# A fused embedding, attention and tower kernel: side turns, softmax scaling and head rearranged

## The chip, the cores and the metric

The kernel runs on one core of a Trainium2 chip. The metric is the device time in microseconds (us). The tables are on the device in one array; ids, weights and features are inputs too.

## The reference

1024 samples have 33 fields each. Every field is one row of 128 numbers from its own table, picked by the sample's id. Cut to what matters:

```python
e = stack([tbl_f[ids[:, f]] for f in range(33)], axis=1)        # 1024 x 33 x 128
row, col = np.triu_indices(33, k=1)                              # 528 pairs of fields
inner = e[:, row] * e[:, col]                                    # 1024 x 528 x 128
fm = relu(einsum('bpd,ad->bpa', inner, attn_W) + attn_b)
scores = einsum('ba,bpa->bp', gnn_feature, fm)
attn = softmax(scores, axis=1)
attn_output = einsum('bp,bpd->bd', attn, inner) * 100.0
h = concatenate([gnn_feature, attn_output, gnn_feature], axis=1)
h = maximum(h @ W_top1 + b_top1, 0); h = maximum(h @ W_top2 + b_top2, 0)
return h @ W_top3
```

## The kernel before

**Tiling.** A set is 4 samples, a block 4 sets (16 samples), a tile 32 sets (128 samples): 256 sets, 64 blocks, 8 tiles. Feature numbers lie on the 128 partitions. For each set VectorE forms all pairwise products, 4 x 528 = 2112 columns, in one instruction: the fields of a sample are stored with their first 16 repeated behind them (33 + 16), so that pairs (i, i + k), k = 1 to 16, are one strided read (`product`, line 338).

**TensorE's turns.** The products of a set are multiplied by the attention weights in two turns of three banks: A(s) for the first 1056 columns, B(s) for the rest. The first 704 columns are multiplied in full fp32 (line 602), the other 1408 in three fp32r passes (lines 592 to 594): ScalarE rounds the product to `high` (`make_high`, line 476), VectorE subtracts to get `low` (`remainder`, line 345). The third chunk of A(s) is the first that needs `low`. Sets 0 and 1 are all fp32. ScalarE empties the banks of each turn with bias and ReLU (`relu`, line 468) into `fm`; the score matmuls C (`score`, line 638) multiply two sets of `fm` by the samples' features and leave 528 scores of each sample on its own partition. Each x, high, low and fm buffer is a ring of three.

**Side turns.** S(m) transposes the gathered fields 0 to 31 of block m + 1 (line 669) into one bank of its turn; ScalarE copies them into `fields` in three pieces, the third of which is field 32 from `last_t` (`copy_side`, lines 487 to 492). In the two other banks the turn forms the final products of block m - 10, softmax weights by embeddings (`final`, line 655), which VectorE multiplies by the fields and sums (`side_sums`, lines 352 and 357). Turns take the two halves of six banks in alternation, in the order of the list `turns`, and `free_slot` makes each wait until the turn two places before it has been emptied. Field 32 of a whole tile is gathered by one transfer (`gather_last`), transposed between A(e + 1) and B(e + 1) of a tile's first pair, and copied by ScalarE (`copy_last`, line 498).

**Order by hand.** Every engine's order is written out in a loop over even sets e; TensorE: side turn (if e is 2 or a multiple of 4), A(e), C for sets e - 2 and e - 1, B(e), A(e + 1), B(e + 1). VectorE: product(e + 2), side sums, product(e + 3), remainder(e + 1), remainder(e + 2). ScalarE: relu B(e - 1), high(e + 1), side copies, relu A(e), high(e + 2), relu B(e), relu A(e + 1).

**Softmax.** At the first pair of the next tile VectorE takes the maximum (line 370), ScalarE the exponential into `weights` (line 523, between high(e + 2) and relu B(e)), VectorE the reciprocal times 100 (lines 379 and 381) and four multiplications into `normed` (line 391), and at the second pair a 32 x 32 transpose (line 396). From the third pair on ScalarE fills the block-diagonal weights `diag` (`diag_pieces`, line 505) that the final products use.

**Head and tail.** SP loads ids and weights, VectorE adds the table offsets to the ids, GpSimd issues one indirect gather for each set, and TensorE warms up with 40 matmuls on the identity (line 677) before it transposes sets 0 to 3 (`transpose_first`'s work stands inline, line 682). Each set of block 0 is copied by ScalarE (line 458) and completed by two VectorE copies (`wrap_first`, lines 309 and 312). In the tail TensorE interleaves tower matmuls (line 726) with the last tile's final products.

## Time and profile before

| | |
|---|---|
| median of three runs | 1255.94 us (1254.12 to 1256.07) |
| the profiled execution's own time | 1254.24 us |
| its span in the profile | 1252.4 us |
| granted TensorE clock, mean | 1.0 |
| TensorE matmuls busy | 1224.8 us |
| VectorE busy | 1110.7 us |
| ScalarE busy | 1010.8 us |
| GpSimd busy | 448.9 us |

How to read it: the spans are those of one profiled execution, which lies 1.8 us under its device time. PE is TensorE's matmuls and PEld its weight loads, DVE is VectorE, ACT ScalarE, POOL GpSimd. In a timeline row stand start, duration, engine, source line, operation, output and inputs, shapes and count; in brackets the idle time before it and what ended it.

### The profile page before, as it was taken

How to read it: one execution, taken by the hardware profiler on the slowest of the kernel's cores; microseconds unless marked ns; L12 is line 12 of the kernel's file. 1: busy time of each engine (PE TensorE's matmuls, PEld its weight loads, DVE VectorE, ACT ScalarE, POOL GpSimd, SP SyncE). 2: the span in 40 equal slices, each digit the busy share in tenths (PEclk: the TensorE clock that was granted, in tenths of full speed). 3: DMA queues.
4: the chain of work that ended last, by engine and by line, in shares of the span. 5: the costliest groups of instructions: out<-in, count | busy, mean ns of one | idle time of the engine just before them, and what ended most of it. 6: DMA issues, size and time to landing. Idle time of an engine off the chain costs nothing.

```text
span 1252.4 us, 22399 instructions
## 1 busy us (share of the span) xinstructions
PE 1224.8 (98%) x9156; PEld 916.1 (73%) x9156; DVE 1110.7 (89%) x726; ACT 1010.8 (81%) x1062; POOL 448.9 (36%) x400
## 2 busy tenths in 40 slices
PE   7999999999999999999999999999999999999999
PEld 6677767777777776777777777777767777677766
DVE  4888899999999999899999999999999999999963
ACT  3788789887898888888888878888888888888762
POOL 7755432323433334332442332532332332331000
PEclk9999999999999999999999999999999999999999
DMA  3100000000000000000000000000000000000000
GB/s 97 26 18 16 14 16 12 18 13 14 18 15 15 18 14 16 18 14 14 18 16 13 18 17 11 20 16 12 18 15 12 19 18 12 16 18 10 1 1 1
DMA packets 10638, 20.79 MB, mean 17 GB/s; under 512 B 5029, under 2 KB 5802, under 8 KB 10538
## 3 DMA queue, kind: packets, MB, share of 16 engines
q0 software_dynamic: 8448, 17.32, 5.5%
q1 hardware_dynamic: 1946, 2.05, 0.6%
q8 instruction: 74, 1.21, 0.4%
q14 instruction: 26, 0.21, 0.1%
q10 hardware_dynamic: 144, 0.00, 0.0%
HBM read 19.34 MB, written 0.00 MB: 15 GB/s over the span
## 4 chain that ended last, share of the span: by engine, by line
PE 84%; DVE 11%; ACT 3%; issue 2%; DVEq 0%; POOL 0%; ACTq 0%; POOLq 0%
PE main_psum L602 21%; PE scores_psum L638 16%; PE main_psum L592 14%; PE main_psum L594 12%; PE main_psum L593 12%; DVE x L338 6%; PE main_psum L655 3%; DVE low L345 3%; PE main_psum L726 2%; PE main_psum L669 2%; ACT fm L468 1%; DVE normed_t L396 1%; ACT high L476 1%; PE main_psum L677 1%; DVE neg_max L370 0%
## 5 line engine op out<-in xcount | busy, mean ns | idle before, releaser
L468 ACT ACTIVATE fm<-main_psum,attn_bias 128x1056 f32<-128x1056 f32 x512 | 584.4, 1142 | 190.7 <-PE main_psum L594 185.6
L338 DVE TENSOR_TENSOR x<-fields 128x2112 f32<-128x2112 f32 (+1 forms) x257 | 602.1, 2346 | 78.5 <-PE main_psum L594 38.8
L242 POOL DMA_INDIRECT emb<-table,index x256 | 375.4, 1466 | 625.5 <-PE main_psum L655 564.5
L592 PE MATMUL main_psum<-high,attn_w_high 128*128 128x352 f32 x1016 | 409.3, 403 | 11.2 <-DVE low L345 10.6
L345 DVE TENSOR_TENSOR low<-x,high 128x1408 fp32r<-128x1408 f32 x254 | 400.7, 1619 | 3.9 <-ACT high L476 3.6
L602 PE MATMUL main_psum<-x,attn_w 128*128 128x352 f32 x1028 | 357.7, 470 | 9.3 <-ACT fm L468 7.5
L476 ACT ACTIVATE high<-x 128x1408 fp32r<-128x1408 f32 x254 | 348.4, 1372 | 4.6 <-DVE x L338 4.6
L594 PE MATMUL main_psum<-low,attn_w_high 128*128 128x352 f32 x1016 | 328.4, 323 | 0.0
L593 PE MATMUL main_psum<-high,attn_w_low 128*128 128x352 f32 x1016 | 327.5, 322 | 0.0
L592 PEld LDWEIGHTS main_psum<-high,attn_w_high 128*128 128x128 f32 x1016 | 191.1, 188 | 105.7 <-ACT fm L468 28.4
L638 PE MATMUL scores_psum<-fm,gnn_col 128*32 128x264 f32 x4096 | 254.4, 389 | 0.0
L602 PEld LDWEIGHTS main_psum<-x,attn_w 128*128 128x128 f32 x1028 | 181.2, 189 | 77.2 <-ACT fm L468 10.1
L593 PEld LDWEIGHTS main_psum<-high,attn_w_low 128*128 128x128 f32 x1016 | 191.5, 188 | 24.6
L638 PEld LDWEIGHTS scores_psum<-fm,gnn_col 128*32 128x32 f32 x4096 | 120.0, 109 | 99.2 <-issue 28.0
L594 PEld LDWEIGHTS main_psum<-low,attn_w_high 128*128 128x128 f32 x1016 | 190.5, 188 | 0.0
L352 DVE TENSOR_TENSOR weighted<-main_psum,fields 128x528 f32<-128x528 f32 x60 | 42.3, 706 | 33.8 <-PE main_psum L655 33.7
L655 PE MATMUL main_psum<-diag,emb 128*128 128x132 f32 x480 | 64.3, 277 | 0.2 <-ACT fm L468 0.2
L655 PEld LDWEIGHTS main_psum<-diag,emb 128*128 128x128 f32 x480 | 58.9, 190 | 2.2 <-issue 1.5
L357 DVE TENSOR_REDUCE attn_out<-weighted 128x16 f32<-128x528 f32 x64 | 45.0, 703 | 2.2
L271 POOL COPY gnn_col<-gnn 128x16 f32<-128x16 f32 x64 | 45.8, 715 | 0.0
L270 POOL MEMSET gnn_col<- 128x16 f32 x62 | 8.9, 143 | 100.3 <-PE scores_psum L638 100.3
L669 PE MATMUL main_psum<-ident,emb 128*128 128x128 f32 x252 | 40.1, 282 | 0.1
(60 smaller groups left out, 330.8 us busy)
## 6 DMA issues: line engine op xcount, KB each, us to landing
emb<-table,index POOLq DMA_INDIRECT x256, 2.9
w<-w_top SPq DMA_DIRECT2D x1, 768.0 KB, 4.5
gnn<-gnn_t SPq DMA_DIRECT2D x1, 512.0 KB, 3.5
w<-w_top SPq DMA_DIRECT2D x1, 512.0 KB, 5.4
weighted<-ids_cols SPq DMA_DIRECT2D x1, 132.0 KB, 2.3
last_emb<-table,index POOLq DMA_INDIRECT x8, 4.1
attn_w<-attn_w_t SPq DMA_DIRECT2D x1, 64.0 KB, 2.0
out<-result SPq DMA_DIRECT2D x4, 0.9 KB
```

Of the source, the lines that this page charges most:

```text
L242: nc.gpsimd.indirect_dma_start(out=emb[:, n % EMB_RING, v, :], out_offset=None, in_=table, in_offset=bass.IndirectOffsetOnAxis(ap=index[:, ...
L338: nc.vector.tensor_tensor(to.rearrange("p (g k i) -> p g k i", g=rows, k=SHIFTS), left, right, ALU.mult).then_inc(product_ready, 1)
L345: nc.vector.tensor_tensor(low[:, s % SPLIT_RING, :], x[:, s % X_RING, PLAIN:2 * HALF], high[:, s % SPLIT_RING, :].bitcast(fp32), ALU.subtr ...
L468: nc.scalar.activation(fm[:, s % FM_RING, HALF * part:HALF * (part + 1)].rearrange("p (c n) -> p c n", c=3), main_psum[:, at:at + 3, 0:CHU ...
L476: nc.scalar.activation(high[:, s % SPLIT_RING, :], x[:, s % X_RING, PLAIN:2 * HALF], ACT.Copy).then_inc(high_made, 1)
L592: nc.tensor.matmul(to, attn_w_high[:, :], h, start=True, stop=False)
L593: nc.tensor.matmul(to, attn_w_low[:, :], h, start=False, stop=False)
L594: return nc.tensor.matmul(to, attn_w_high[:, :], l, start=False, stop=True)
L602: last = nc.tensor.matmul(main_psum[:, at + c, 0:CHUNK], attn_w[:, :], x[:, s % X_RING, CHUNK * c:CHUNK * (c + 1)], start=True, stop=True)
L638: last = nc.tensor.matmul(scores_psum[TSETS * g:TSETS * (g + 1), c, 0:BANKED], gnn_col[:, n % 2, v, g, :], fm[:, s % FM_RING, cols], start ...
L655: last = nc.tensor.matmul(banks[:, v // 2, at:at + MOVING], emb[:, n % EMB_RING, v, :], diag[:, t, :, :].rearrange("p g i -> p (g i)"), st ...
L669: last = nc.tensor.transpose(main_psum[:, at, P * v:P * (v + 1)], emb[:, n % EMB_RING, v, :], ident[:, :])
```

## The change

Six edits:

- The side turn S(m) stands between A(e) and the score matmuls on TensorE. ScalarE does relu A(e) ahead of the side copies.
- VectorE's order is product(e + 2), remainder(e + 1), side sums, maximum, product(e + 3), remainder(e + 2).
- The softmax weights are scaled by four ScalarE instructions (`normalize`): one behind relu A(e + 1) in the tile's first pair, three behind relu A(e) in the second. VectorE keeps the reciprocal. The factor 100 is put into the second part of `w1` once.
- Field 32 of the next tile is transposed in the side turn whose block number is 4 in its tile, behind the field transposes, into free columns of the turn's second bank, and copied by VectorE. Its gather is issued at the third block of the tile before.
- Sets 1 to 3 of block 0 are completed by ScalarE copies; sets 2 and 3 are transposed behind A(0).
- The head warms up with 16 matmuls and two times 4 between transposes; the index addition is split, so that gathers start after 16 columns; remainders 2 and 3 stand in the first pass of the loop.

```diff
-    WARM_UP = 40
+    WARM_UP, WARM_BETWEEN = 16, 4
+    FIRST_INDEX = 16
+    LAST_TURN = 4
...
+        norm_parts = [(normed[:, 0:low_rows, :], square[:, 0:low_rows, 0:KEPT]),
+                      (normed[:, low_rows:KEPT, SHIFTS:KEPT], square[:, low_rows:KEPT, SHIFTS:KEPT]),
+                      (normed[:, low_rows:FIELDS, 0:SHIFTS], square[:, low_rows:FIELDS, FIELDS:WRAPPED]),
+                      (normed[:, KEPT, SHIFTS:KEPT], square[:, SHIFTS:KEPT, KEPT])]
...
         for s in range(SETS):
+            turns.append(("A", s))
             if s == 2:
                 turns.append(("S", 0))
             if s % BSETS == 0 and s > 0:
                 turns.append(("S", s // BSETS))
-            turns += [("A", s), ("B", s)]
+            turns.append(("B", s))
...
-        def last_tile(e):
-            return e // TSETS + 1 if e % TSETS == 0 and e // TSETS + 1 < TILES else None
+        def side_last(m):
+            return m // TBLOCKS + 1 if m % TBLOCKS == LAST_TURN and m // TBLOCKS + 1 < TILES else None
...
-            gather_last(1)
             pool.wait_ge(ident_zeroed, 2)
             pool.wait_ge(gnn_loaded, 16)
+            pool.wait_ge(index_ready, 3)
...
-                if n % TBLOCKS == 2 and T + 2 < TILES:
-                    gather_last(T + 2)
+                if n % TBLOCKS == 2 and T + 1 < TILES:
+                    gather_last(T + 1)
...
-                    dve.wait_ge(first_copied, v + 1)
-                    dve.wait_ge(first_wrapped, 2 * (v + 1))
+                    dve.wait_ge(first_copied, 1 + SIDE_COPIES * v)
+                    dve.wait_ge(first_wrapped, 2)
...
             def side_sums(m):
-                n = side_final(m)
+                n, T, at = side_final(m), side_last(m), slot("S", m)
                 if n is not None:
-                    at = slot("S", m)
                     final(n, main_psum[:, at + 1:at + 3, :])
-            square = weights[:, 0:FIELDS * WRAPPED].rearrange("p (i j) -> p i j", j=WRAPPED)
+                if T is not None:
+                    dve.wait_ge(last_filled, T + 1)
+                    wait(dve, fields_copied, SIDE_COPIES * (TBLOCKS * (T - 1) - 1))
+                    nc.vector.tensor_copy(last_t[:, T % 2, :], main_psum[:, at + 1, 2 * MOVING:2 * MOVING + P]).then_inc(
+                        last_copied, 1)
...
+            def softmax_scale(T):
                 dve.wait_ge(exp_done, T + 1)
-                nc.vector.reciprocal(total[:, 1:2], total[:, 0:1]).then_inc(scale_step, 1)
-                dve.wait_ge(scale_step, 2 * T + 1)
-                nc.vector.tensor_scalar(total[:, 2:3], total[:, 1:2], 100.0, None, ALU.mult).then_inc(scale_step, 1)
-                dve.wait_ge(scale_step, 2 * T + 2)
-                wait(dve, weights_turned, T)
-                scale = total[:, 2:3]
-                low_rows = SHIFTS + 1
-                for to, source in (
-                        (normed[:, 0:low_rows, :], square[:, 0:low_rows, 0:KEPT]),
-                        (normed[:, low_rows:KEPT, SHIFTS:KEPT], square[:, low_rows:KEPT, SHIFTS:KEPT]),
-                        (normed[:, low_rows:FIELDS, 0:SHIFTS], square[:, low_rows:FIELDS, FIELDS:WRAPPED]),
-                        (normed[:, KEPT, SHIFTS:KEPT], square[:, SHIFTS:KEPT, KEPT])):
-                    nc.vector.tensor_scalar(to, source, scale, None, ALU.mult).then_inc(normed_ready, 1)
+                wait(dve, normed_ready, NORM_OPS * T)
+                nc.vector.reciprocal(total[:, 1:2], total[:, 0:1]).then_inc(scale_ready, 1)
...
+            for part in (slice(TILES, TILES + FIRST_INDEX), slice(TILES + FIRST_INDEX, TILES + SETS)):
+                nc.vector.tensor_tensor(index[:, part], ids_raw[:, part],
+                                        base[:, 0:1].to_broadcast([P, part.stop - part.start]), ALU.add).then_inc(
+                                            index_ready, 1)
...
-            wrap_first(0)
+            wrap_first()
             product(0)
-            wrap_first(1)
             product(1)
-            wrap_first(2)
-            wrap_first(3)
             for e in range(0, SETS, 2):
                 T, t = e // TSETS, e % TSETS
                 if e + 2 < SETS:
                     product(e + 2)
-                m = side_before(e)
+                if e > 2:
+                    remainder(e + 1)
+                m = side_within(e)
                 if m is not None:
                     side_sums(m)
+                if t == 0 and T >= 1:
+                    softmax_max(T - 1)
                 if e + 3 < SETS:
                     product(e + 3)
-                if t == 0 and T >= 1:
-                    softmax_max(T - 1)
-                if e + 1 >= WHOLE:
-                    remainder(e + 1)
                 if e + 2 < SETS:
                     remainder(e + 2)
+                if e == 0:
+                    remainder(3)
                 if t == 0 and T >= 1:
-                    softmax_norm(T - 1)
+                    softmax_scale(T - 1)
                 if t == 2 and T >= 1:
                     softmax_turn(T - 1)
                 if e == 2 * BSETS:
                     dve.wait_ge(tower_loaded, 80)
                     nc.vector.tensor_tensor(w1[:, 0, :], w1[:, 0, :], w1[:, 2, :], ALU.add).then_inc(w1_summed, 1)
+                    nc.vector.tensor_scalar(w1[:, 1, :], w1[:, 1, :], 100.0, None, ALU.mult).then_inc(w1_summed, 1)
...
+                if v > 0:
+                    nc.scalar.activation(to[:, :, FIELDS:WRAPPED], source[:, :, 0:SHIFTS], ACT.Copy).then_inc(
+                        first_copied, 1)
+                    act.wait_ge(last_copied, 1)
+                    nc.scalar.activation(to[:, :, KEPT:FIELDS], last_t[:, 0, GROUPS * v:GROUPS * (v + 1)].rearrange(
+                        "p (g o) -> p g o", o=1), ACT.Copy).then_inc(first_copied, 1)
...
+            def normalize(T, part):
+                act.wait_ge(scale_ready, T + 1)
+                wait(act, weights_turned, T)
+                to, source = norm_parts[part]
+                nc.scalar.activation(to, source, ACT.Copy, scale=total[:, 1:2]).then_inc(normed_ready, 1)
...
-            copy_last(0, scores_psum[:, 1, 0:P])
-            for v in range(BSETS):
+            act.wait_ge(last_filled, 1)
+            nc.scalar.activation(last_t[:, 0, :], scores_psum[:, 1, 0:P], ACT.Copy).then_inc(last_copied, 1)
+            for v in range(BSETS - 1):
...
-                m = side_before(e)
+                relu("A", e)
+                if e == 0:
+                    copy_first(BSETS - 1)
+                m = side_within(e)
                 if m is not None:
                     copy_side(m)
-                relu("A", e)
-                if e + 2 < SETS:
+                if t == 2 and T >= 1:
+                    for part in (1, 2, 3):
+                        normalize(T - 1, part)
+                if 0 < e < SETS - 2:
                     make_high(e + 2)
                 if t == 0 and T >= 1:
                     exponentials(T - 1)
                 diag_pieces(e)
                 relu("B", e)
                 relu("A", e + 1)
-                if last_tile(e) is not None:
-                    copy_last(last_tile(e), scores_psum[:, 1, 0:P])
+                if e == 0:
+                    make_high(2)
+                if t == 0 and T >= 1:
+                    normalize(T - 1, 0)
             relu("B", SETS - 1)
             exponentials(TILES - 1)
+            for part in range(NORM_OPS):
+                normalize(TILES - 1, part)
...
+                if side_last(i) is not None:
+                    pe.wait_ge(last_copied, side_last(i) + 1)
...
-                    pe.wait_ge(first_copied, BSETS)
-                    pe.wait_ge(first_wrapped, 2 * BSETS)
+                    pe.wait_ge(first_copied, 1 + SIDE_COPIES * (BSETS - 2))
...
-                if t == 0:
-                    wait(pe, exp_done, T)
-                    pe.wait_ge(last_copied, min(T + 2, TILES))
+                if t == 0 and T > 0:
+                    pe.wait_ge(exp_done, T)
+                elif t == 0:
+                    pe.wait_ge(first_copied, 1 + SIDE_COPIES * (BSETS - 1))
+                    pe.wait_ge(last_copied, 1)
...
+                if side_last(m) is not None:
+                    transpose_last(side_last(m), main_psum[:, at + 1, 2 * MOVING:2 * MOVING + P])
...
+            def warm_up(count):
+                for _ in range(count):
+                    nc.tensor.matmul(main_psum[:, 0, 0:P], ident[:, :], ident[:, :], start=True, stop=True)
+            def transpose_first(v):
                 bank = main_psum[:, 3 + v, :] if v < 3 else scores_psum[:, 0, :]
                 pe.wait_ge(first_gathered[v], 16)
                 nc.tensor.transpose(bank[:, 0:P], emb[:, 0, v, :], ident[:, :]).then_inc(first_filled, 1)
+            pe.wait_ge(ident_made, 1)
+            warm_up(WARM_UP)
+            transpose_last(0, scores_psum[:, 1, 0:P])
+            transpose_first(0)
+            warm_up(WARM_BETWEEN)
+            transpose_first(1)
+            warm_up(WARM_BETWEEN)
             pe.wait_ge(consts_loaded, 32)
             pe.wait_ge(attn_w_split, 2)
             for e in range(0, SETS, 2):
-                m = side_before(e)
+                main_a(e)
+                if e == 0:
+                    transpose_first(2)
+                    transpose_first(3)
+                m = side_within(e)
                 if m is not None:
                     side(m)
-                main_a(e)
                 if e > 0:
                     score(e - 2)
                     score(e - 1)
                 main_b(e)
                 main_a(e + 1)
-                if last_tile(e) is not None:
-                    wait(pe, exp_done, e // TSETS)
-                    transpose_last(last_tile(e), scores_psum[:, 1, 0:P])
                 main_b(e + 1)
             side(BLOCKS)
```

## Rows read from the trace of the kernel before

**Rows 1.** The page: busy time of each engine; the chain that ended last, by engine.
```profile
PE 1224.8 (98%) x9156; PEld 916.1 (73%) x9156; DVE 1110.7 (89%) x726; ACT 1010.8 (81%) x1062; POOL 448.9 (36%) x400
...
PE 84%; DVE 11%; ACT 3%; issue 2%; DVEq 0%; POOL 0%; ACTq 0%; POOLq 0%
```

**Rows 2.** Timeline of TensorE: first transpose of a side turn; start, duration, engine.
```profile
165.36 0.33 PE L669 MATMUL main_psum<-ident,emb 128*128 128x128 f32 x1
...
240.19 0.27 PE L669 MATMUL main_psum<-ident,emb 128*128 128x128 f32 x1
...
611.74 0.33 PE L669 MATMUL main_psum<-ident,emb 128*128 128x128 f32 x1
...
631.30 0.33 PE L669 MATMUL main_psum<-ident,emb 128*128 128x128 f32 x1
...
687.68 0.38 PE L669 MATMUL main_psum<-ident,emb 128*128 128x128 f32 x2
...
705.98 0.33 PE L669 MATMUL main_psum<-ident,emb 128*128 128x128 f32 x1
```

**Rows 3.** List of waits: who waited for whom: total, times, longest.
```profile
PEld main_psum L592 <- DVE low L345: 23.2, 22, 2.2
```

**Rows 4.** Timeline of a pair with no side turn, from A(e) on.
```profile
715.82 1.45 PE L602 MATMUL main_psum<-x,attn_w 128*128 128x352 f32 x4
...
717.05 1.37 ACT L476 ACTIVATE high<-x 128x1408 fp32r<-128x1408 f32 x1
...
717.85 2.36 DVE L338 TENSOR_TENSOR x<-fields 128x2112 f32<-128x2112 f32 x1 [0.76 <-PE main_psum L594]
...
718.32 1.13 ACT L468 ACTIVATE fm<-main_psum,attn_bias 128x1056 f32<-128x1056 f32 x1
...
719.60 0.19 PEld L592 LDWEIGHTS main_psum<-high,attn_w_high 128*128 128x128 f32 x1 [0.42 <-ACT fm L468]
...
720.12 3.15 DVE L345 TENSOR_TENSOR low<-x,high 128x1408 fp32r<-128x1408 f32 x2
...
721.15 1.05 PE L602 MATMUL main_psum<-x,attn_w 128*128 128x352 f32 x3
```

**Rows 5.** Timeline behind a tile boundary, the block that starts at 611.74.
```profile
618.34 1.24 ACT L523 ACTIVATE weights<-scores_psum,neg_max 128x528 f32<-128x528 f32 x1 [0.78 <-DVE neg_max L373]
...
619.43 1.14 ACT L468 ACTIVATE fm<-main_psum,attn_bias 128x1056 f32<-128x1056 f32 x1
...
620.62 0.43 PE L592 MATMUL main_psum<-high,attn_w_high 128*128 128x352 f32 x1
...
621.69 1.44 DVE L391 TENSOR_SCALAR normed<-weights,total 128x544 f32<-128x544 f32 x4
...
622.39 1.14 ACT L468 ACTIVATE fm<-main_psum,attn_bias 128x1056 f32<-128x1056 f32 x1 [0.32 <-PE main_psum L594]
...
625.86 0.19 PEld L592 LDWEIGHTS main_psum<-high,attn_w_high 128*128 128x128 f32 x1 [0.42 <-ACT fm L468]
```

**Rows 6.** ScalarE's groups by form: count, busy and mean ns of one.
```profile
L487 ACT ACTIVATE fields<-main_psum 128x512 f32<-128x512 f32 x63 | 37.7, 598 | 0.0
```

**Rows 7.** Timeline of the head, and the landing time of set 0's gather.
```profile
1.53 10.83 PE L677 MATMUL main_psum<-ident 128*128 128x128 f32 x80 [1.53 <-POOL ident L276]
...
5.28 0.94 POOL L242 DMA_INDIRECT emb<-table,index  x1 [0.31 <-issue]
...
DMA to landing us min/median/max: 2.6/2.6/2.6
...
14.69 2.01 PE L602 MATMUL main_psum<-x,attn_w 128*128 128x352 f32 x6 [1.79 <-DVE x L338]
...
28.95 4.63 DVE L338 TENSOR_TENSOR x<-fields 128x2112 f32<-128x2112 f32 x2 [4.04 <-ACT fields L492]
...
37.23 0.66 PE L669 MATMUL main_psum<-ident,emb 128*128 128x128 f32 x4
```

**Rows 8.** Timeline of VectorE in the tail.
```profile
1226.58 0.71 DVE L352 TENSOR_TENSOR weighted<-main_psum,fields 128x528 f32<-128x528 f32 x1 [5.48 <-PE main_psum L655]
```

More of the change, by code:

```diff
@@ L89, in dlrm_tower_kernel @@
         neg_max = sb("neg_max", [P, 2])
-        total = sb("total", [P, 3])
+        total = sb("total", [P, 2])
         result = sb("result", [P, LANE])
@@ L440, in _ @@
             softmax_max(T)
-            softmax_norm(T)
+            softmax_scale(T)
             softmax_turn(T)
@@ L457, in copy_first @@
                 bank = main_psum[:, 3 + v, :] if v < 3 else scores_psum[:, 0, :]
-                nc.scalar.activation(fields[:, 0, GROUPS * v:GROUPS * (v + 1), 0:KEPT],
-                                     bank[:, 0:P].rearrange("p (g j) -> p g j", g=GROUPS), ACT.Copy).then_inc(
-                                         first_copied, 1)
+                to = fields[:, 0, GROUPS * v:GROUPS * (v + 1), :]
+                source = bank[:, 0:P].rearrange("p (g j) -> p g j", g=GROUPS)
+                nc.scalar.activation(to[:, :, 0:KEPT], source, ACT.Copy).then_inc(first_copied, 1)
+                if v > 0:
[4 more added lines that the diff above has]
+                        "p (g o) -> p g o", o=1), ACT.Copy).then_inc(first_copied, 1)
             def relu(kind, s):
@@ L493, in copy_side @@
                     "p (b o) -> p b o", o=1), ACT.Copy).then_inc(fields_copied, 1)
-            def copy_last(T, bank):
-                act.wait_ge(last_filled, T + 1)
-                wait(act, fields_copied, SIDE_COPIES * (TBLOCKS * (T - 1) - 1))
-                nc.scalar.activation(last_t[:, T % 2, :], bank, ACT.Copy).then_inc(last_copied, 1)
             def fill_diag(T, g, sets):
@@ L671, in side @@
                     last.then_inc(transposed, 1)
+                if side_last(m) is not None:
+                    transpose_last(side_last(m), main_psum[:, at + 1, 2 * MOVING:2 * MOVING + P])
                 if f is not None:
                     final(f, main_psum[:, at + 1:at + 3, :])
-            pe.wait_ge(ident_made, 1)
-            for _ in range(WARM_UP):
-                nc.tensor.matmul(main_psum[:, 0, 0:P], ident[:, :], ident[:, :], start=True, stop=True)
-            transpose_last(0, scores_psum[:, 1, 0:P])
-            for v in range(BSETS):
+            def warm_up(count):
+                for _ in range(count):
+                    nc.tensor.matmul(main_psum[:, 0, 0:P], ident[:, :], ident[:, :], start=True, stop=True)
+            def transpose_first(v):
                 bank = main_psum[:, 3 + v, :] if v < 3 else scores_psum[:, 0, :]
@@ L731, in _ @@
             pe.wait_ge(tower_loaded, 80)
-            pe.wait_ge(w1_summed, 1)
+            pe.wait_ge(w1_summed, 2)
             pe.wait_ge(relu_done, 2 * SETS)
```

17 lines of the change are left out of this document (8 added, 9 removed).

## The prediction

> Names: a pair is an even set e and e+1. A(s) and B(s) are the two TensorE turns of set s, C the score matmuls of the two sets before, S(m) the side turn of block m. All times are us. Copies, exponentials and ReLUs are ScalarE's; "relu A(e)" empties the banks of A(e). "high" and "low" are the two halves of a split product, the low one being VectorE's remainder.
>
> **What bounds the kernel.** I read the page first: TensorE is busy for 98% of the span and carries 84% of the chain that ended last [rows 1]. That bounds what any reordering can give: only the places where TensorE stands still, plus the two ends. So the second view is the timeline of TensorE's side turns, which start once per block of four sets. A regular block takes 705.98 - 687.68 = 18.30, and inside it the side pair takes 715.82 - 705.98 = 9.84, the plain pair 8.46 [rows 2, 4]. The blocks behind a tile boundary are longer: 19.56 for the first one, and 687.68 - 611.74 = 75.94 for the first four, against 73.20, so a boundary costs 2.74. At the first of the seven boundaries it costs only 240.19 - 165.36 - 73.20 = 1.63, since no final products hang on the side turns yet [rows 2]. Together 1.63 + 6 x 2.74 = 18.1. Third, the list of waits: TensorE's weight loads waited 23.2 in 22 cases for VectorE's remainder, up to 2.2 at a time [rows 3]; that is the boundaries' stall, and one in the head.
>
> **A regular pair before and after.** Rows 4 are one plain pair, A(e) at 715.82. A(e+1) starts at 721.15 and its third chunk, some 1.1 later, needs low(e+1). VectorE waits 0.76 for A(e), does product(e+3), and only then both remainders in 3.15 from 720.12, so low(e+1) is there at 721.7, about 0.5 before it must be. Anything extra on VectorE larger than that stalls TensorE. After the change the order is product(e+2), remainder(e+1), product(e+3), remainder(e+2). Remainder(e+1) can start once ScalarE has made high(e+1), 717.05 + 1.37 = 718.4, so low(e+1) is ready at 720.0: 2.2 of room in place of 0.5. Then product(e+3) to 722.3 (2.3 each, from two in 4.63 [rows 7]), remainder(e+2) to 723.9, product(e+4) to 726.2; the next high comes at 718.4 + 8.46 = 726.9. VectorE's 7.7 fit into 8.46, in a side pair 7.7 and 1.4 for the final product and its sum (0.71 [rows 8] and about as much) into 9.84. So the new order costs nothing in regular pairs, and it gains nothing either, as TensorE did not wait for VectorE there.
>
> TensorE itself: S moves from before A(e) to between A(e) and C. The same matmuls are issued; A(e) follows B(e-1), as in a plain pair. Before the S turn A(e) had to wait for relu B(e-1), now S waits for it, with A(e) of about 1.8 as cover. ScalarE does relu A(e) before the side copies, so B(e) gets its bank earlier. I take zero, with -0.1 and +0.1 per side turn as the bounds (62 turns, 6 either way), since both kinds of pair now run at the plain pair's tightness. New wait: the banks of S(m) are next used by A(e+1), 6.7 after A(e) starts. The copies end near 4.5 and VectorE's multiplication near 4.9 (low(e+1) until 4.2, then 0.7), so 1.8 is spare.
>
> **The tile boundary.** Pair t=0 in rows 5: the exponential starts at 618.34, delays relu B(e) to 619.43, and B(e+1) starts at 620.62, right behind that ReLU's end of 620.57. So this pair's delay is the exponential's, not only VectorE's; removing the remainder's stall ahead of it and the transpose of field 32 buys almost nothing there (C ends at the same time, the maximum 0.15 earlier). I keep 0.4 of delay here. The later stalls are VectorE's: the four multiplications of 1.44 [rows 5], the 32x32 transpose, the sums. The multiplications leave VectorE, and each low(e+1) has 2.2 of room. These stalls go.
>
> What replaces them is ScalarE's. Price of the scaling there: a copy of 512 elements takes 0.60 [rows 6], of 1408 takes 1.37 and a ReLU with a bias pointer of 1056 takes 1.13 [rows 4], so 0.86 ns an element, 0.16 fixed, and some 0.07 for the pointer. The parts hold 544, 240, 256 and 16 elements: 0.70, 0.44, 0.45, 0.24 to 0.31, about 1.9 in all, 1.5 with their overlap. Bounds: 1.44 (VectorE's own) and 4 x 0.7. Part 0 stands ahead of relu B(e+1) (622.39 before): it can start when VectorE has passed product(e+3), remainder(e+2) and the reciprocal, near 622.1, and holds the ReLU back by 0.5. That matters, because ScalarE is tight: relu A(e) ends at 719.45 and B(e) starts at 719.60, and the same wait stands before B(e+2) at 625.86 [rows 4, 5]. So B(e+2) is 0.5 late. Parts 1 to 3 stand behind relu A(e+2) and hold high(e+4) and relu B(e+2) back by 0.9, of which 0.5 was idle and 0.3 is slack before B(e+3): 0.1. The next pairs keep the diagonal fills, 0.1 to 0.25. Boundary after: 0.4 + 0.1 (a weight load that no longer runs ahead) + 0.5 + 0.1 + 0.2 = 1.3. Gain 6 x (2.74 - 1.3) + (1.63 - 1.3) = 9.0, bounds 5 and 13.
>
> Field 32: the transpose goes into the side turn, 0.1 on TensorE in seven of them, +0.8; its copy of 128 columns joins VectorE behind the sums (0.14 at the product's rate, 0.3 at most, as 512 columns cost ScalarE 0.60), where low(e+2) still has over 1 of room: zero. On GpSimd the gather of the next tile's field 32 is issued some two blocks (37) ahead of its use, and a gather lands in 2.6 [rows 7]: zero. The extra scaling of w1 is one VectorE operation of 512 columns in pair 8, 0.55 at the product's rate, hidden in the pair's 0.7 of spare time.
>
> **The head.** TensorE warms up from 1.53 to 12.36 while set 0's gather, issued at 5.28, lands 2.6 later; A(0) starts at 14.69, 2.4 behind the warm-up [rows 7]. With 16 warm-ups in place of 40, at 0.27 each by that row or somewhat more at the start, it is free between 5.9 and 7, in any case before the gather. The index of the first sets is ready 0.25 sooner, so set 0 lands at 7.6 and A(0) starts at 7.6 + 2.4 = 10.0, 4.7 earlier. Later gathers follow at 1.25 each (8.9, 10.1, 11.4) and just keep ahead. VectorE loses six small copies, so products 1 to 3 follow without a gap: 13.4, 15.7, 17.9. high(2) at 19.2 and low(2) at 20.9 give A(2) its last chunk, S(0) runs at 21.6, its copies end at 23.9 and product(4) starts at 24.0; before it was 28.95, after an idle 4.04 [rows 7]. Product(4) to 26.3, high(4) to 27.8, relu B(2) to 28.9, B(3), then A(4) at 30.4. Before, turn S(1) opened that pair at 37.23. Gain 6.8. Least: the 4.04 wait comes back in part, 4; most, 7.5. SP's load of gnn waits for set 3's gather and starts 0.3 earlier; GpSimd's columns for block 0 come by 17.1, C needs them at 22.
>
> **The tail.** Before the last eight final products VectorE waits 5.48 for TensorE, which is in its tower matmuls [rows 8]: the softmax's steps end that much too early. The scaling now takes 0.5 more and precedes the first tower ReLU, which comes 2 later and may hold the fourth tower job 0.1 back. +0.1.
>
> **Sum.** -6.8 - 9.0 + 0.8 + 0.1 = -14.9; the profiled execution's 1254.24 becomes 1239.3. The median of the three runs, 1255.94, stands 1.7 above it; the after-run's scatter can lie on either side, and I name 1239.5.
>
> **Rivals.**
> (1) ScalarE eats the boundary's gain. If the scaling's 1.9 and its waits come through whole (ScalarE has 0.15 to spare per pair), a boundary costs 1.3 + 1.3 = 2.6 and only the head is left: 1254.2 - 6.8 + 0.9 = 1248.3. For: rows 4 and 5 show the tight ReLUs. Against: two idle stretches of 0.5 and more lie in these pairs. Chance 0.15. The Trainium skill, "ScalarE: Activation LUTs", Rules for kernel authors, says to give multiplications to VectorE, not ScalarE; by that rule this rival is the likely one. The trace bears out only the unit price (1.9 against 1.44), not that VectorE had the time.
> (2) Slower: the side turn's banks gate A(e+1). VectorE's multiplication of the final products must come within 6.7 of A(e)'s start; I expect 4.9. If VectorE ran one product (2.3) later, A(e+1) would wait 0.5 in each of 61 side turns, +31: 1270. It decides from 1.8 of lateness on, and outweighs the gain at 2.05. Against: VectorE's work fits its pair. Chance 0.04.
> (3) Regular blocks get shorter: the 0.1 by which A(e) starts late behind relu B(e-1) in the side pair vanishes, 62 x 0.1: 1233. Against: the plain pair has the same lateness. Chance 0.12.
> (4) The head gives half, because ScalarE's longer list of copies (three per set) or C's columns hold something back: 1243. Chance 0.12.
>
> Forecast 0.56, own range 1235 to 1243. The range 1232 to 1247.5 takes in rivals 3 and 4 and part of 1. A measurement of this kernel tells 0.2% from no change (1253.4 to 1258.5): faster 0.94, same 0.02, slower 0.04.
>
> **What would show it.** Regular blocks at 18.3; the first block of a tile near 19.1 and the second near 18.4; B(e+2) waiting for relu A(e+2); remainder(e+1) ahead of product(e+3), VectorE's idle time before it released by ScalarE; A(0) near 10 and A(4) near 30.4; no wait of TensorE for the remainder outside the head. Wrong if regular blocks move by over 0.1, if the second block stays at 19.5, or if A(4) comes after 33.5.

## The result and the profile after

| | before | after |
|---|---|---|
| median | 1256.01 us | 1226.06 us (1225.99 to 1226.27) |
| profiled execution | 1254.24 us | 1225.99 us |
| span | 1252.4 us | 1224.2 us |

The ratio is 0.9765 (95% interval 0.9748 to 0.9782): 30 us less, where 16.4 had been forecast against the median. The forecast was 1239.5, its range ended at 1232.0. The page after, busy times and the chain that ended last:

```profile
PE 1211.8 (99%) x9124; PEld 916.4 (75%) x9124; DVE 1095.1 (89%) x689; ACT 1016.8 (83%) x1093; POOL 508.4 (42%) x400
...
PE 92%; ACT 5%; issue 1%; DVE 1%; DMA 0%; POOL 0%; ACTq 0%; DVEq 0%
```

TensorE's matmuls now stand on 92% of the chain, VectorE on 1% where it had 11% [rows 1]. Where the 28.2 of the spans went is read from the starts of the side turns, as in rows 2. After the change, with S(m) about 1.67 into its pair:

```profile
31.58 0.38 PE L695 MATMUL main_psum<-ident,emb 128*128 128x128 f32 x2
...
189.19 0.38 PE L695 MATMUL main_psum<-ident,emb 128*128 128x128 f32 x2
...
593.59 0.38 PE L695 MATMUL main_psum<-ident,emb 128*128 128x128 f32 x2
...
612.88 0.38 PE L695 MATMUL main_psum<-ident,emb 128*128 128x128 f32 x2
...
631.15 0.38 PE L695 MATMUL main_psum<-ident,emb 128*128 128x128 f32 x2
...
667.71 0.49 PE L695 MATMUL main_psum<-ident,emb 128*128 128x128 f32 x3
...
686.10 0.38 PE L695 MATMUL main_psum<-ident,emb 128*128 128x128 f32 x2
...
704.39 0.38 PE L695 MATMUL main_psum<-ident,emb 128*128 128x128 f32 x2
...
1145.99 0.38 PE L695 MATMUL main_psum<-ident,emb 128*128 128x128 f32 x2
```

Of before, beside rows 2, the side turns of blocks 10 and 62:

```profile
203.34 0.38 PE L669 MATMUL main_psum<-ident,emb 128*128 128x128 f32 x2
...
1172.36 0.33 PE L669 MATMUL main_psum<-ident,emb 128*128 128x128 f32 x1
```

- Head, to the start of the pair of S(1): 37.23 [rows 7] before, 29.91 after: 7.3.
- Blocks 1 to 9: 203.34 - 37.23 = 166.11 before, 189.19 - 31.58 = 157.61 after: 8.5.
- Blocks 10 to 61: 1172.36 - 203.34 = 969.02, now 1145.99 - 189.19 = 956.80: 12.2. The first four blocks behind a boundary took 75.94 [rows 2] and take 667.71 - 593.59 = 74.12, 1.8 less at each of six boundaries; the first went from 19.56 to 19.29, the second from 19.5 to 18.27. The regular block with field 32's transpose takes 686.10 - 667.71 = 18.39, the one behind it 704.39 - 686.10 = 18.29, before 18.30; most of the other regular blocks now take 18.24 to 18.27.
- Tail: the remaining 0.2.

The forecast had only the first boundary's 0.3 for the second item, and that is most of the miss.

**The early blocks.** Before, block 2's side turn, with no final products in it, timeline:

```profile
55.54 0.66 PE L669 MATMUL main_psum<-ident,emb 128*128 128x128 f32 x4
...
55.72 1.14 ACT L468 ACTIVATE fm<-main_psum,attn_bias 128x1056 f32<-128x1056 f32 x1 [0.24 <-PE main_psum L594]
...
56.91 0.89 PEld L602 LDWEIGHTS main_psum<-x,attn_w 128*128 128x128 f32 x4 [0.96 <-ACT fm L468]
...
56.92 1.45 PE L602 MATMUL main_psum<-x,attn_w 128*128 128x352 f32 x4 [0.72 <-ACT fm L468]
```

After, the same block:

```profile
47.33 1.14 ACT L478 ACTIVATE fm<-main_psum,attn_bias 128x1056 f32<-128x1056 f32 x1 [0.24 <-PE main_psum L617]
...
48.91 0.60 PE L695 MATMUL main_psum<-ident,emb 128*128 128x128 f32 x4
...
49.45 1.99 PE L664 MATMUL scores_psum<-fm,gnn_col 128*32 128x264 f32 x32
```

Before, A(e) starts 1.38 behind the four transposes, when relu B(e-1) has ended at 56.86; they fill 0.4 of it, and A(e)'s weight loads stand for the other 0.96. After, A(e) runs under that ReLU and S(2) is followed at once by the scores. The block goes from 55.54 - 37.23 = 18.31 to 48.91 - 31.58 = 17.33. The list of waits before had shown it too, beside the row that the prediction used:

```profile
PE main_psum L602 <- ACT fm L468: 7.5, 11, 0.8
```

**The boundary after**, timeline of the block that starts at 593.59:

```profile
600.55 0.43 PE L615 MATMUL main_psum<-high,attn_w_high 128*128 128x352 f32 x1 [0.24 <-ACT fm L478]
...
602.18 0.76 ACT L536 ACTIVATE normed<-weights,total 128x544 f32<-128x544 f32 x1 [0.62 <-DVE total L393]
...
605.78 0.19 PEld L615 LDWEIGHTS main_psum<-high,attn_w_high 128*128 128x128 f32 x1 [0.42 <-issue]
...
606.17 1.13 ACT L536 ACTIVATE normed<-weights,total 128x240 f32<-128x240 f32 x3
...
607.20 1.37 ACT L486 ACTIVATE high<-x 128x1408 fp32r<-128x1408 f32 x1
...
608.47 2.16 ACT L478 ACTIVATE fm<-main_psum,attn_bias 128x1056 f32<-128x1056 f32 x2
...
609.64 0.42 PE L615 MATMUL main_psum<-high,attn_w_high 128*128 128x352 f32 x1 [0.48 <-ACT fm L478]
```

B(e+1) starts at 600.55 behind the exponential's delay, as forecast (0.4 late). The first scaling part waits 0.62 for the reciprocal. B(e+2) at 605.78 waits for nothing that was forecast: only its weight loads stand the usual 0.42. B(e+3) at 609.64 is 0.64 late, behind three parts, high and relu B(e+2). The wait of TensorE's weight loads for the remainder, 23.2 in 22 cases [rows 3], is now one wait in the head:

```profile
PEld main_psum L615 <- DVE low L355: 1.8, 1, 1.8
```

The scaling parts by form (busy, mean ns):

```profile
L536 ACT ACTIVATE normed<-weights,total 128x544 f32<-128x544 f32 x8 | 6.1, 764 | 4.3 <-DVE total L393 4.3
...
L536 ACT ACTIVATE normed<-weights,total 128x256 f32<-128x256 f32 x8 | 4.1, 515 | 0.0
...
L536 ACT ACTIVATE normed<-weights,total 128x240 f32<-128x240 f32 x8 | 4.0, 503 | 0.0
...
L536 ACT ACTIVATE normed<-weights,total 128x16 f32<-128x16 f32 x8 | 2.5, 316 | 0.0
```

Together 2.10 against the 1.9 of the working. The Trainium skill, "ScalarE: Activation LUTs", What ACT_TABLE_LOAD costs, gives 280 ns and 0.833 ns a column for an instruction with one pointer operand. The estimate from these figures is 733 ns for 544 columns; the trace has 764.

**The head after:**

```profile
1.53 5.09 PEld L705 LDWEIGHTS main_psum<-ident 128*128 128x128 f32 x32 [1.53 <-POOL ident L286]
...
9.98 2.01 PE L625 MATMUL main_psum<-x,attn_w 128*128 128x352 f32 x6
...
23.50 4.63 DVE L348 TENSOR_TENSOR x<-fields 128x2112 f32<-128x2112 f32 x2 [0.60 <-ACT fields L502]
...
29.91 1.34 PE L625 MATMUL main_psum<-x,attn_w 128*128 128x352 f32 x4
```

A(0) at 9.98 (forecast 10.0), product(4) at 23.50 (24.0), A(4) at 29.91 (30.4).

### The profile page after: what moved, and what is told of

It is laid out like the page before. It is cut to its first block, busy times and chain, and to the rows that moved or that the text cites. A ratio compares the mean times of both kernels' runs of the same rounds, so it can differ in the third digit from the quotient of the medians.

```text
span 1224.2 us, 22298 instructions
## 1 busy us (share of the span) xinstructions
PE 1211.8 (99%) x9124; PEld 916.4 (75%) x9124; DVE 1095.1 (89%) x689; ACT 1016.8 (83%) x1093; POOL 508.4 (42%) x400
## 4 chain that ended last, share of the span: by engine, by line
PE 92%; ACT 5%; issue 1%; DVE 1%; DMA 0%; POOL 0%; ACTq 0%; DVEq 0%
PE main_psum L625 24%; PE scores_psum L664 19%; PE main_psum L615 15%; PE main_psum L617 12%; PE main_psum L616 12%; PE main_psum L681 4%; ACT fm L478 3%; PE main_psum L695 2%; PE main_psum L762 2%; ACT high L486 1%; DVE low L355 1%; ACT normed L536 1%; PE scores_psum L681 0%; DMA emb<-table,index 0%; DVE x L348 0%
## 5 line engine op out<-in xcount | busy, mean ns | idle before, releaser
L252 POOL DMA_INDIRECT emb<-table,index x256 | 389.4, 1521 | 563.3 <-PE main_psum L681 502.3
L355 DVE TENSOR_TENSOR low<-x,high 128x1408 fp32r<-128x1408 f32 x254 | 412.0, 1622 | 89.7 <-ACT high L486 89.5
L615 PE MATMUL main_psum<-high,attn_w_high 128*128 128x352 f32 x1016 | 413.5, 407 | 7.2 <-ACT fm L478 5.9
L281 POOL COPY gnn_col<-gnn 128x16 f32<-128x16 f32 x64 | 88.8, 1388 | 0.0
L510 ACT ACTIVATE diag<-normed_t 32x264 f32<-32x264 f32 (+2 forms) x58 | 38.6, 665 | 1.1
```

The lines of the kernel that those rows point to most:

```text
L252: nc.gpsimd.indirect_dma_start(out=emb[:, n % EMB_RING, v, :], out_offset=None, in_=table, in_offset=bass.IndirectOffsetOnAxis(ap=index[:, ...
L281: nc.gpsimd.tensor_copy(diagonal(n), gnn[:, BROWS * n:BROWS * (n + 1)].rearrange("p (v g) -> p v g", g=GROUPS)).then_inc(gnn_ready, 1)
L355: nc.vector.tensor_tensor(low[:, s % SPLIT_RING, :], x[:, s % X_RING, PLAIN:2 * HALF], high[:, s % SPLIT_RING, :].bitcast(fp32), ALU.subtr ...
L615: nc.tensor.matmul(to, attn_w_high[:, :], h, start=True, stop=False)
```

## The experiments

Each ran against the kernel before on the same chip; ratios with 95% intervals.

**1. The side turn alone, early blocks.** On the kernel before:

```diff
+        def late(m):
+            return m < FINAL_LAG
...
+            elif late(m):
+                turns += [("A", s), ("S", m), ("B", s)]
...
+                if m is not None and late(m):
+                    side(m)
```

ScalarE's side copies move with it, behind relu A(e).

> The kernel before with the side turn moved behind A(e) for blocks 0 to 9 alone, the turns that carry no final products. Theory: before, these short turns (0.44) left A(e) waiting about 0.95 for relu B(e-1), and A(e) now covers that wait; blocks 1 to 7 come down from 18.31 to 17.35, blocks 8 and 9 in part, 8 to 9.5 us in all, about 1247. Rival: the gain is spread evenly over the 62 side turns, so ten of them give under 2 us, 1254.

Measured: 1250.86 against 1255.19, ratio 0.9965 (0.9953 to 0.9978), 4.3 less in place of 8 to 9.5. The blocks did as the theory said: 1 to 7 at 17.35 in place of 18.31, block 8 at 18.24 in place of 19.56, and block 9 in its turn, together 8.3 from the start of the pair of S(1). The head took 4.7 of it back, as that pair starts at 42.0 in place of 37.2. In this head A(2) stands in front of S(0), and TensorE runs slowly for a first stretch from 19 to 23, behind an idle one of 2.15. Product(4) starts at 30.90 in place of 28.95, high and low(3) come as much later, and TensorE stands still for 3.76:

```profile
19.15 3.70 PE L626 MATMUL main_psum<-x,attn_w 128*128 128x352 f32 x6 [2.15 <-issue]
...
37.12 0.66 PE L599 MATMUL main_psum<-high,attn_w_high 128*128 128x352 f32 x1 [3.76 <-DVE low L350]
...
40.80 2.50 PE L609 MATMUL main_psum<-x,attn_w 128*128 128x352 f32 x4
```

Then its matmuls run at half speed: four fp32 ones take 2.50 where they take 1.45 [rows 4]. The rows of two windows have the granted clock, third column from the right, as a share of full speed:

```profile
19.00:23.00 4.00, 3.85 (x8) 2.31 (x9) 2.35 (x3) 1.49 (x2) 3.39 (x3) 0.57 0.99 336
...
37.00:43.00 6.00, 5.88 (x17) 5.03 (x17) 3.87 (x3) 3.10 (x3) 5.37 (x3) 0.50 0.09 22
```

0.50 is the lower of TensorE's two levels (1.2 GHz against 2.4). The Trainium skill, "TensorE: Matmul & The Clock Gate", Part 1, names these two levels; the trace agrees. Of the 4.7, 1.95 is the later product(4), and most of the rest goes in the second slow stretch.

**2. The side turn alone, all later blocks.** The same edit with

```diff
-            return m < FINAL_LAG
+            return m >= FINAL_LAG
```

> The kernel before with the side turn moved for blocks 10 on alone, VectorE's order as before. Theory: VectorE has the side sums ahead of product(e+3) and remainder(e+1), and they now wait 1.7 longer for the final products, so low(e+1) comes about 1.1 after A(e+1) needs it in each of some 53 side turns: slower, 1256 + 50 to 60, about 1310, with TensorE waiting for the remainder. Rival: the two orders are independent, TensorE's regular blocks stay at 18.3, 1252 to 1256.

Measured: 1294.83, ratio 1.0312 (1.0294 to 1.0329), 40 slower; forecast 50 to 60, right in kind. A regular block takes 19.12 in place of 18.30: the waits are there, at 0.8 where 1.1 was expected. VectorE waits for the final products ahead of all else, and TensorE for the remainder:

```profile
711.49 0.71 DVE L357 TENSOR_TENSOR weighted<-main_psum,fields 128x528 f32<-128x528 f32 x1 [2.06 <-PE main_psum L662]
...
716.79 0.43 PE L599 MATMUL main_psum<-high,attn_w_high 128*128 128x352 f32 x1 [0.59 <-DVE low L350]
```

**3. VectorE's order alone.**

```diff
+                if e > 2:
+                    remainder(e + 1)
                 m = side_before(e)
                 if m is not None:
                     side_sums(m)
+                if t == 0 and T >= 1:
+                    softmax_max(T - 1)
                 if e + 3 < SETS:
                     product(e + 3)
-                if t == 0 and T >= 1:
-                    softmax_max(T - 1)
-                if e + 1 >= WHOLE:
+                if e == 2:
                     remainder(e + 1)
```

> The kernel before with VectorE's new order alone (remainder(e+1) ahead of the side sums and product(e+3)). Theory: TensorE's waits for the remainder behind the tile boundaries (some 21 us in the list, partly covered by the exponential's delay) go: second block of a tile from 19.5 to 18.4, first block from 19.56 to about 19, 8 us less (5 to 12), 1248; regular blocks stay at 18.3. Rival: the exponential and the scaling hold the boundary, under 3 us.

Measured: 1261.56, ratio 1.0047 (1.0031 to 1.0064), 6 slower. Both theories fall. The first block of a tile did improve, from 19.56 to 18.6, but the second went from 19.5 to between 20.7 and 22.5:

```profile
635.88 2.12 DVE L396 STREAM_TRANSPOSE normed_t<-normed 128x1056 f32<-128x1056 f32 x1
...
641.63 0.70 DVE L352 TENSOR_TENSOR weighted<-main_psum,fields 128x528 f32<-128x528 f32 x1
...
642.47 0.40 PE L594 MATMUL main_psum<-high,attn_w_high 128*128 128x352 f32 x1 [2.26 <-DVE weighted L352]
```

The transpose and the remainder now stand ahead of the final product. It ends at 642.33, and B(e), which needs the banks of S(m), waits 2.26 for it. This is the slower rival's mechanism, at another turn. In the order before, the sums came first and the remainder was late; in this one the banks are.

The wait is there at all six later boundaries, 2.25 to 2.56 long, but the second block takes 20.7 to 21.0 at three of them and 22.3 to 22.5 at the other three. There the granted clock fell behind the wait. One of them:

```profile
340.31 0.40 PE L594 MATMUL main_psum<-high,attn_w_high 128*128 128x352 f32 x1 [2.26 <-DVE weighted L352]
...
342.17 2.55 PE L604 MATMUL main_psum<-x,attn_w 128*128 128x352 f32 x4
...
341.00:345.00 4.00, 4.00 (x14) 3.00 (x13) 3.70 (x2) 1.14 (x1) 3.85 (x4) 0.57 0.14 33
```

0.43 of 4 us is 1.7 lost at each of the three, 5.2 together. Between the profiled executions the run is 7.4 slower (1261.61 against 1254.24): these 5.2, 1.5 in the head, and only 0.5 for all the boundary blocks at full clock, where the first block's 0.95 and the second's 1.2 nearly cancel. So by itself the order is worth about nothing, and most of its price is the clock behind the wait that it makes.

The 1.5 in the head is TensorE's pace too, as the head is that of the kernel before. The same 40 warm-up matmuls took 0.9 longer than in rows 7, so A(0) starts at 15.62 in place of 14.69, and in the window from 20 to 24 the granted clock was 0.57, behind an idle stretch of 2.10. The kernel before has an idle stretch of 2.16 there, and its profiled execution kept the full clock.

```profile
1.53 11.75 PE L679 MATMUL main_psum<-ident 128*128 128x128 f32 x80 [1.53 <-POOL ident L276]
...
20.00:24.00 4.00, 4.00 (x9) 2.34 (x8) 3.02 (x2) 2.05 (x2) 3.39 (x3) 0.57 0.74 237
```

The kernel before scatters by as much: its executions with a mean clock of 1.000 took 1253.98 to 1254.79, those with 0.997 to 0.999 took 1254.59 to 1256.57. The one whose profile is shown was one of the former, and of the latter no trace was kept. All executions of the changed kernel show 1.000 and lie within 0.3. So up to some 1.5 of the 30 us is most likely TensorE's clock in the head of the kernel before; no run isolates it.

**4. Both together,** the rest as before: the edits of 1 and 3 with

```diff
-            return m < FINAL_LAG
+            return m >= 1
```

> The kernel before with both moves together: VectorE's new order, and every side turn but the first behind A(e); scaling on VectorE, field 32, head and warm-up as before. Theory: each move alone leaves VectorE's final product or remainder late, together they do not: blocks 1 to 7 at 17.4, regular blocks at 18.3, a boundary's first two blocks at 18.6 and 19.1, 1234 to 1239. Rival: the moves' costs add up as the two runs alone suggest (+40 and +6, with 4 back from the early blocks), over 1290.

Measured: 1235.25, ratio 0.9839 (0.9822 to 0.9855). 20 of the 30 us are these two moves, which are +40 and +6 by themselves (with 4 back early). Boundary blocks take 18.65 and 19.23, regular ones 18.25.

**5. The scaling back on VectorE.**

```diff
+                for to, source in norm_parts:
+                    nc.vector.tensor_scalar(to, source, total[:, 1:2], None, ALU.mult).then_inc(normed_ready, 1)
```

ScalarE's `normalize` goes.

> The changed kernel with the four scalings back on VectorE. Theory: ScalarE's three late parts cost 0.64 before B(e+3) at each boundary, which goes; VectorE gets 1.5 more, its final product in the next side turn comes about 1.2 too late for A(e+1)'s banks: 0 to 5 us slower than the changed kernel, 1226 to 1231. Rival: taking the scaling off VectorE is where the boundary's gain comes from: 8 us or more slower, 1234 and up.

Measured: 1226.32, ratio 0.9768 (0.9751 to 0.9784): no difference from 1226.06. The first block falls from 19.28 to 18.62, the second rises from 18.28 to 19.07. Where the four multiplications run is worth nothing in this kernel. The Trainium skill, "ScalarE: Activation LUTs", Rules for kernel authors, would give them to VectorE. Their unit price is the lower one there (1.44 [rows 5] against 2.10), but neither side wins in the kernel's time.

**6. The short warm-up alone,** on the kernel before.

```diff
-    WARM_UP = 40
+    WARM_UP = 16
```

> The kernel before with 16 warm-up matmuls in place of 40. Theory: A(0) starts at about 10 in place of 14.7 and the head from there on keeps its steps, 4 to 4.7 less, 1251, unless TensorE's longer waits in this head bring the granted clock down to half for a stretch, as in the run with the early side turns moved (0.81 in 20 to 45): then 1252 to 1254. Rival: block 0's later gathers, now the bound, take the gain away: under 2.

Measured: 1258.82, ratio 1.0020 (1.0008 to 1.0031): slower, where 1251, or 1252 to 1254 with a lower clock, had been expected. Nine of its ten executions took 1257.1 to 1259.4, one 1252.2. TensorE was early, and then stood in front of field 32's transpose, whose gather GpSimd issues behind nine others, at 18.94:

```profile
26.03 0.47 PE L661 MATMUL scores_psum<-ident,last_emb 128*128 128x128 f32 x1 [6.23 <-DMA last_emb<-table,index]
```

6.23 of idle time, and during it the clock fell again:

```profile
25.00:30.00 5.00, 3.97 (x11) 2.54 (x11) 0.00 (x0) 0.43 (x2) 4.53 (x6) 0.55 0.36 100
```

In the changed kernel this transpose stands in a side turn, booked as +0.8, and its head has no such wait. That this is what lets the head be short follows from the two traces; no run changes it alone.

**7. The long warm-up back** in the changed kernel.

```diff
-    WARM_UP, WARM_BETWEEN = 16, 4
+    WARM_UP, WARM_BETWEEN = 40, 0
```

> The changed kernel with 40 warm-up matmuls and none between the first transposes. Theory: A(0) starts at 14.7 again and everything behind it keeps its steps: 4.5 to 4.8 slower than the changed kernel, 1230.7. Rival: the rest of the head was waiting for gathers and catches up: under 2.5.

Measured: 1232.13, ratio 0.9813 (0.9797 to 0.9830), 6.1 slower than 1226.06, over the 4.5 to 4.8 expected. A(0) starts at 14.99, 5.0 later, and the granted clock is 0.72 from 14 to 20, which is the rest.

**8. The early side turns back** in front of A(e), blocks 1 to 9, in the changed kernel.

```diff
+            if early(s):
+                turns.append(("S", s // BSETS))
             turns.append(("A", s))
...
+                if early(e):
+                    side(m)
                 main_a(e)
```

> The changed kernel with the side turns of blocks 1 to 9 back in front of A(e). Theory: A(e) waits 0.95 for relu B(e-1) behind each short side turn again: blocks 1 to 7 go from 17.35 back to 18.3 and blocks 8 and 9 in part, 7 to 9 slower, 1233 to 1235. Rival: what shortened these blocks was VectorE's order: under 2.

Measured: 1234.22, ratio 0.9831 (0.9815 to 0.9848), 8.2 slower than 1226.06, as expected. Blocks 1 to 7 take 18.3 again (side turns at 30.36 and 48.66).

**9. The side sums behind product(e+3)** in the changed kernel.

```diff
+                if e + 3 < SETS:
+                    product(e + 3)
                 m = side_within(e)
                 if m is not None:
                     side_sums(m)
                 if t == 0 and T >= 1:
                     softmax_max(T - 1)
-                if e + 3 < SETS:
-                    product(e + 3)
```

> The changed kernel with VectorE's side sums and maximum behind product(e+3). Theory: the final product ends near 7.2 behind A(e)'s start, A(e+1) needs its banks at 6.7: 0.5 to 0.7 of wait in each of 53 side turns, 27 to 40 slower than the changed kernel, 1253 to 1266, and TensorE's waits name VectorE's final product. Rival: the banks are not what gates, within 3 of 1226.

Measured: 1286.75, ratio 1.0248 (1.0231 to 1.0265), 61 slower than 1226.06, where 27 to 40 had been expected. A regular block takes 18.90, 0.64 more, as expected. A(e+1) there starts right behind VectorE's multiplication, which ends at 725.67, though the profile books the wait as issue and not, as expected, under VectorE:

```profile
724.97 0.70 DVE L362 TENSOR_TENSOR weighted<-main_psum,fields 128x528 f32<-128x528 f32 x1
...
725.77 1.42 PE L625 MATMUL main_psum<-x,attn_w 128*128 128x352 f32 x4 [0.40 <-issue]
```

The boundaries (first block up to 22.5) and the blocks with field 32 (19.95), whose copy comes last, cost the other half, which I had not counted; at four boundaries the granted clock fell as well, for 1.7 each.

**10. The exponential behind relu B(e)** in the changed kernel.

```diff
-                if t == 0 and T >= 1:
-                    exponentials(T - 1)
                 diag_pieces(e)
                 relu("B", e)
+                if t == 0 and T >= 1:
+                    exponentials(T - 1)
```

> The changed kernel with the exponential behind relu B(e) in the tile's first pair. Theory: B(e+1) no longer waits 0.4, but relu A(e+1) comes 0.6 later and A(e+2) waits about 0.5 for it, with part of its usual 0.1 refunded: 0 to 1 slower per boundary at most, 1225.5 to 1230. Rival: that wait was not the exponential's, so nothing moves, within 0.5.

Measured: 1225.95, ratio 0.9766 (0.9749 to 0.9782): no difference; the block stays at 19.28. The time fits both expectations, the trace the theory: B(e+1) starts at 600.15 in place of 600.55, so that delay was the exponential's, and A(e+2) then waits for relu A(e+1) and starts at 602.00 in place of 602.11. The scaling's first part stays at 602.18, and with it all that follows.

```profile
602.00 1.45 PE L627 MATMUL main_psum<-x,attn_w 128*128 128x352 f32 x4 [0.25 <-ACT fm L478]
```

**11. The scaling split.** Parts 2 and 3 behind relu B(e) of the tile's second pair:

```diff
                 if t == 2 and T >= 1:
-                    for part in (1, 2, 3):
-                        normalize(T - 1, part)
+                    normalize(T - 1, 1)
...
                 relu("B", e)
+                if t == 2 and T >= 1:
+                    normalize(T - 1, 2)
+                    normalize(T - 1, 3)
```

> The changed kernel with the second and third small scaling parts put behind relu B(e) of the tile's second pair, the first one left before high(e+2). Theory: the wait of 0.64 before B(e+1) of that pair comes from the parts' 1.0 ahead of high(e+2) and relu B(e); with 0.6 of it moved, 0.4 to 0.6 per boundary comes back, 1222 to 1224. Rival: it comes back elsewhere, in relu A(e+1): within 1 of 1226.

Measured: 1223.54, ratio 0.9745 (0.9729 to 0.9762); first block 18.86.

**12. The maximum between final product and sum**, on top of 11.

```diff
                     f, ALU.mult).then_inc(final_multiplied, 1)
+                if done is not None:
+                    softmax_max(done)
                 dve.wait_ge(final_multiplied, n + 1)
```

> scaling_split with the maximum between VectorE's final product and its sum, so that the exponential starts 0.25 sooner. Theory: 0.25 less at six boundaries, 1222.0. Rival: another wait is as late, within 0.5 of 1223.5.

Measured: 1225.08, ratio 0.9760 (0.9744 to 0.9776), 1.5 slower than 11: both expectations fall. The exponential does start sooner, by 0.26 in its block, but VectorE now waits 0.39 for the scores ahead of the maximum, and the sum has moved from there into its way to the reciprocal, which comes 0.3 later. On it the first scaling part and all of ScalarE behind it wait (0.95 in place of 0.62). First block 19.18.

**13. The reciprocal early**, ahead of remainder(e+2), in the changed kernel:

```diff
+                if t == 0 and T >= 1:
+                    softmax_scale(T - 1)
                 if e + 2 < SETS:
                     remainder(e + 2)
...
-                if t == 0 and T >= 1:
-                    softmax_scale(T - 1)
```

> The changed kernel with the reciprocal between product(e+3) and remainder(e+2) in the tile's first pair. Theory: the rest of a boundary's excess is one chain, product(e+3), remainder(e+2), reciprocal, first scaling part, relu B(e+1), high, relu A, three parts, high, relu B, B(e+3); the first part starts 0.5 to 0.6 sooner, a boundary's first block goes from 19.28 to 18.7 to 18.8, 1222 to 1222.8. Rival: the exponential's delay of 0.4 and the three late parts set it alone, within 0.7 of 1226.

Measured: 1222.49, ratio 0.9739 (0.9723 to 0.9756); first block 18.76.

```profile
600.17 0.75 ACT L536 ACTIVATE normed<-weights,total 128x544 f32<-128x544 f32 x1
...
607.84 0.19 PEld L615 LDWEIGHTS main_psum<-high,attn_w_high 128*128 128x128 f32 x1 [0.25 <-ACT fm L478]
```

The first part starts at 600.17 without a wait, and B(e+3) is 0.12 late in place of 0.64; its weight loads stand for 0.25.

**14. Both,** the edits of 11 and 13.

> scaling_split with the reciprocal between product(e+3) and remainder(e+2). Theory: both shorten the same chain, and the floor is the exponential's 0.4, so they do not add: first block 18.6 to 18.7, 1221.8 to 1222.6. Rival: they add up, 1220 or less.

Measured: 1221.65, ratio 0.9732 (0.9716 to 0.9748); first block 18.63. Alone they gave 2.5 and 3.6, together 4.4 and not 6.1: they share one chain. This is the fastest version, 4.4 below the changed kernel.

## Why the prediction was wrong

- **Regular side turns, "I take zero, ... in both kinds of pair"**: right within its bounds for those with final products (18.30, now 18.24 to 18.29), wrong for blocks 1 to 9. The step took all 62 turns as alike. In nine of them S filled 0.4 of the 1.4 until the ReLU had ended. Measured 8.2 (run 8), priced 0. The prediction's own sign of being wrong, regular blocks that move by over 0.1, came true there with 0.95. The rule of 1.63 at the first boundary, "no final products hang on the side turns yet", stood in the text; the same fact should have been followed to the turns themselves.
- **The boundary**: 1.44 priced at each of the six later ones, 1.82 measured; with field 32's +0.7, blocks 10 to 61 were to give 7.9 and gave 12.2, of which 1.3 is regular blocks. The exponential's 0.4 was right. The 0.5 before B(e+2) was not there: B of a plain pair needs the banks of B(e-1), two turns before it, and not relu A(e). The 0.42 beside it in rows 4 and 5 names the last semaphore that came, not a wait on its bank; after the change the same 0.42 stands at 605.78, booked as issue. The three parts cost 0.64 in place of 0.1. And a late B(e+1) is now partly given back, since A(e+2) then finds its ReLU done.
- **The head**: 6.8 forecast, 7.3 measured, its starts within 0.5. By run 6 the short warm-up alone would have given nothing; what made room for it, most likely, is field 32's place, which I had priced as a loss.
- **The clock**: not considered. It is worth up to 1.5 against the usual execution of the kernel before, nothing against the profiled one.
- **Rivals.** (1) did not happen; the scaling's place is worth nothing (run 5). (2) did not happen in the changed kernel, but it is real: it decides in runs 3 and 9. Its price for the side turns, 31, is near what the regular blocks gave in run 9 (0.64 in each); the boundaries and field 32's copy doubled that. (3) named the right kind of place, side turns that let A(e) start late, but gave it 0.1 in each instead of 0.95 in nine. (4) did not happen.
- **The sum**: -14.9 against -28.2 of the profiled executions: 8.2 of the difference in the early blocks, 4.3 in the later ones, 0.5 in the head, 0.3 in the tail. These terms are read from the traces. Run 8 shows the first by taking it away; runs 11 and 13 show the boundary's chain.

What stays open: how the 0.04 per regular block comes about (it is there in run 4, so it comes with the two moves), which edit lets the head be short, and what the exponential costs once the chain is short; it was moved only with the chain as it is (run 10).

## What to carry to other kernels

When a step is moved that occurs many times, sort its occurrences by what they contain and by what stands before them, and take the price from each kind; a count of equal turns hides the ones that wait. Two orders on two engines can be worth 20 us together and cost 40 and 6 alone (most of the 6 by way of the clock), so a move is to be judged with the order of the engine that serves it. Name for each wait the buffer that it protects, from the code, before its idle time is read as a price.

## What the runs showed of the hardware

An idle stretch of TensorE can cost twice. During stretches of 3.76 and 6.23 in the head the granted clock went to the lower level (0.50 from 37 to 43 in run 1, 0.55 from 25 to 30 in run 6), and matmuls of 352 columns started 0.29 apart in place of 0.16. Behind a stretch of 1.8 to 2.6 it fell in some cases and not in others: in the head in run 3 and not in the profiled execution before, within run 3 at three boundaries of six, and within run 9 at four of seven. Most such falls cost about 1.7. The same 40 warm-up matmuls took 10.83, 11.75 and 11.12 in three executions (before, run 3, run 1), though the clock column shows 1.00 for them. A ScalarE instruction with a pointer for its scale took 316, 503, 515 and 764 ns for 16, 240, 256 and 544 columns, 22 to 31 ns more than the formula of the Trainium skill quoted above gives.
